# Reading expert outputs back rank by rank: reordering the end of a mixture-of-experts pipeline

## Chip, cores and metric

One core of a Trainium2 chip runs the whole kernel. The metric is the device time of one execution in microseconds; a time given for a kernel is the median of its runs, with the lowest and highest beside it. One execution is also recorded by the hardware profiler, and all rows of the trace come from that one.

## The reference, cut to what matters

The model is a layer with three residual steps on 512 tokens of width 512: attention to a masked context, causal self-attention, and a mixture of experts. Only the third concerns the change:

```python
shared = (silu(h @ shared_gate.T) * (h @ shared_up.T)) @ shared_down.T
shared = sigmoid(h @ shared_expert_gate.T) * shared
probs = softmax(h @ router.T)                     # 64 experts
top_vals, top_idx = top_k(probs, 8)
top_vals = top_vals / sum(top_vals)
for e in range(64):
    g, u = split(h @ gate_up[e].T)                # 2 x 128
    expert_out += ((silu(g) * u) @ down[e].T) * comb[:, e]
x = x + expert_out + shared                       # h = layernorm(x)
```

Every token has exactly 8 of the 64 experts. All arithmetic is fp32.

## The kernel before, in words

*Earlier stages.* Cross attention, self-attention and routing come first. The routing leaves, for each pair of token and chosen expert, the token's number, the weight and a rank: the number of chosen experts of that token with a smaller index, 0 to 7 (lines 842 to 892). So a token's eight experts, taken in the order of their index, have ranks 0 to 7. Routing also computes the shared expert's hidden products into two banks of PSUM and its silu (`ssil`), lines 903 to 953.

*Items.* An item is one expert with up to SL = 112 of its tokens. There are 64 items for the 64 experts, then item 64 for the first overflow (an expert with more than 112 tokens); PIPED = 65 items run in a software pipeline (block from line 1107). Further overflow items, `more` of them, would run one by one in a block of their own behind it; in these inputs `more` is 0: the trace shows 65 gathers and 65 scatters.

*The pipeline.* `groups` (line 1096) calls `step(q, m)` for items q*16 + m: the first group of 16 written out with 6 steps of fill ahead of it, two groups in a loop, the last group written out with 2 steps more. In the step of item n each engine works on several items, in this order:

- PE (line 1204): gate and up products of n (L1086), down product of n-1 as three products of split operands (L1093), transposes of the gathered tokens of n+2 (L1065), index product of n+5 (L1037).
- ACT (line 1176): upper part of the down weights of n+1, silu of n, scaled output `eo` of n-1 (L1191), copy of the transposed tokens of n+2.
- DVE (line 1145): `hid` of n (L1150 to L1155), lower part of the down weights of n+1 (`dn_lo`, L1160), slot numbers of n+5 (L1043, L1044), `pick_slots` of n+6 (L1031).
- POOL (line 1128): gather of the tokens of n+5 (L1048) and scatter of the outputs of n-1 (L1053), both indirect DMAs. A scatter writes each token's weighted output to row `rank * 512 + token` of the DRAM tensor `rows`; nothing is added there.
- SP (line 1109): weights of the item 16 places ahead, into the 16 `places`; the last two experts' weights were loaded long before into `last`.

At the end of the block POOL waits for all scatters (line 1142), then all engines meet at a barrier (L1106).

*The tail.* A second block (from line 1251) begins on every engine with a load of `more`, a compare and a branch over the overflow items (L1254, L1243). Then SP reads `rows` back, 8 rows for each token, into `part`, which lies over places 0 to 10. It goes by tiles of 128 tokens:

```python
for t in range(NT):
    first = ld_soon if t == NT - 1 else ld_p[t]
    sp.dma_start(part[:, t, 0:PE_ROWS], rows_of[t, :, 0:PE_ROWS]).then_inc(first, 16)
    sp.dma_start(part[:, t, PE_ROWS:TOP], rows_of[t, :, PE_ROWS:TOP]).then_inc(ld_p[t], 16)
```

PE sums ranks 0 to 3 of a tile in PSUM by products with the identity (L1369), DVE sums ranks 4 to 7 with one reduction (L1315), adds the residual (L1319) and PE's sum (L1322), and SP writes the tile out (L1274). Beside the reads, DVE forms the shared expert's hidden product (L1308), PE its four down products (L1358), and DVE adds them, gated, to the residual `xt` (L1311).

Of the kernel before, what the change touches and what calls it, by code (L numbers as in the profile page):

```python
# [5 lines left out]
ALU = mybir.AluOpType  # L6
# [16 lines left out]
def build_program(nc, x, ctx_both, mask, consts, w_qkv, w_out, w_router, w_shared, w_expert, out, tokens, rows):  # L23
# [29 lines left out]
    with ExitStack() as st:  # L53
# [903 lines left out]
        with ExitStack() as ph:  # L957
# [5 lines left out]
            pick = sbp("pick", [P, 2, NT, SL], BF16)  # L963
# [9 lines left out]
            part = flat[:, 0:NT * TOP * D].rearrange("p (t k d) -> p t k d", t=NT, k=TOP)  # L973
            shid = sbp("shid", [P, T])
            total = gathered
# [31 lines left out]
            PIPED = E + 1  # L1007

            def exists(q, m):
                return not isinstance(q, int) or 0 <= item(q, m) < PIPED  # L1010

# [10 lines left out]
            def column(eng, q, m):  # L1022

                if isinstance(q, int) and item(q, m) == E:
                    return one(eng.value_load(over_e[0:1, 0:1], min_val=0, max_val=E - 1))
                return one(item(q, m))
# [30 lines left out]
            def move(pool, what, b, u, n, done):  # L1057


                nc.gpsimd.sem_inc(pool_steps, 1)  # L1060
                what(b, u, SL).then_inc(done, 16)
# [7 lines left out]
            def of_last(q, m):  # L1069
                return isinstance(q, int) and E - LAST <= item(q, m) < E  # L1070

            def place(q, m):

                return last[:, item(q, m) - E + LAST] if of_last(q, m) else places[:, m % GROUP]
# [20 lines left out]

            def groups(eng, step, ahead):
# [9 lines left out]
            with nc.Block() as block:  # L1106
                @block.sync
                def _(sp):
                    def load(q, m, e):
# [9 lines left out]
                    for m in range(GROUP - LAST):  # L1119
                        load(E // GROUP - 1, m, one(item(E // GROUP - 1, m)))  # L1120

                    load(E // GROUP, 0, bass.ds(sp.value_load(over_e[0:1, 0:1], min_val=0, max_val=E - 1), 1))

                @block.gpsimd
                def _(pool):
                    pool.wait_ge(tokens_stored, 16)

                    def step(q, m):
                        if exists(q, m + 5):
# [3 lines left out]
                            move(pool, gather, u % GB, u, n, ld_g[u % GB])  # L1133
                        if exists(q, m - 1):
                            n, u = item(q, m - 1), (m - 1) % GROUP
                            pool.wait_ge(eo_ready, n + 1)
                            move(pool, scatter, u % EB, u, n, st_e[u % EB])
# [6 lines left out]
                def _(vec):  # L1144
                    def step(q, m):
                        if exists(q, m):
# [20 lines left out]
                        if exists(q, m + 6):  # L1167
                            n, u = item(q, m + 6), (m + 6) % GROUP
                            at_least(vec, idx_done, n - 1)
                            pick_slots(u % 2, jtab[:, one(n)], column(vec, q, m + 6)).then_inc(picked, 1)  # L1170

                    groups(vec, step, 6)

                @block.scalar
                def _(act):
                    def step(q, m):
# [26 lines left out]
                def _(pe):  # L1203
                    def step(q, m):
                        if exists(q, m):
# [3 lines left out]
                            at_least(pe, hid_ready, n * 3 - 5)  # L1209
                            gate_up(u % 2, place(q, m)).then_inc(gu_done, 1)  # L1210
                        if exists(q, m - 1):
# [3 lines left out]
                            at_least(pe, eo_ready, n - 1)  # L1215
                            down(u % 2, u % DB, 4 + u % 2).then_inc(eo_done, 1)
# [5 lines left out]
                        if exists(q, m + 5):  # L1222
# [3 lines left out]
                            index_products(u % 2, column(pe, q, m + 5)).then_inc(idx_done, 1)  # L1226

                    groups(pe, step, 6)


            ov_load, ov_picked, ov_idx_done = semp("ov_load"), semp("ov_picked"), semp("ov_idx_done")
            ov_idx, ov_gathered, ov_turned = semp("ov_idx"), semp("ov_gathered"), semp("ov_turned")
            ov_sT, ov_gu, ov_sil, ov_hid = semp("ov_sT"), semp("ov_gu"), semp("ov_sil"), semp("ov_hid")
            ov_out, ov_scaled, ov_stored = semp("ov_out"), semp("ov_scaled"), semp("ov_stored")
            sp_steps, ld_soon = semp("sp_steps"), semp("ld_soon")
            PE_ROWS = 4
            sh_hid, sh_out = semp("sh_hid"), semp("sh_out")
# [200 lines left out]
```

## Time and profile before

| what | value |
|---|---|
| median of 3 runs (lowest to highest) | 470.56 us (470.25 to 472.91) |
| profiled execution, its own time | 469.77 us |
| its span, first to last instruction | 468.1 us |
| what lies around the span | 1.67 us |
| mean granted TensorE clock | 0.923 |
| PE, DVE, ACT, POOL busy in the span | 84%, 55%, 35%, 33% |
| reads of `rows` in the tail | 8 of 1024 KB, 12.3 us median from issue to landing |

PE, DVE, ACT, POOL and SP are TensorE, VectorE, ScalarE, GpSimd and SyncE; PEld is TensorE's weight load, and a name with a q (SPq) stands for that engine's sequencer, which issues DMAs, branches and semaphore operations. L1053 is line 1053 of the kernel. A granted clock of 1.00 is 2.4 GHz, 0.50 is 1.2 GHz. A fp32 matmul has two records on PE. Where a row ends in brackets, they hold the idle time of the engine before it and what ended it; "issue" means that the engine waited for nothing that the profile shows.

### The profile page before, as it was taken

How to read it: one execution, taken by the hardware profiler on the slowest of the kernel's cores; microseconds unless marked ns; L12 is line 12 of the kernel's file. 1: busy time of each engine (PE TensorE's matmuls, PEld its weight loads, DVE VectorE, ACT ScalarE, POOL GpSimd, SP SyncE). 2: the span in 40 equal slices, each digit the busy share in tenths (PEclk: the TensorE clock that was granted, in tenths of full speed). 3: DMA queues.
4: the chain of work that ended last, by engine and by line, in shares of the span. 5: the costliest groups of instructions: out<-in, count | busy, mean ns of one | idle time of the engine just before them, and what ended most of it. 6: DMA issues, size and time to landing. Idle time of an engine off the chain costs nothing. (4 is left out here: it accounts for less than half of the span.)

```text
span 468.1 us, 9632 instructions
## 1 busy us (share of the span) xinstructions
PE 391.2 (84%) x2982; PEld 304.5 (65%) x2983; DVE 259.2 (55%) x848; ACT 166.0 (35%) x325; POOL 155.6 (33%) x181
## 2 busy tenths in 40 slices
PE   1589886699968995929999999998999999994575
PEld 1477572344437843519978989897999899993222
DVE  5211022310049636676777868686777778751397
ACT  1210111301133403504555656564556656662000
POOL 5424110000000002013555656565765656653000
PEclk9899997899986597966999999999999999998699
DMA  7989863599642001001999989898999952321794
GB/s 242 332 296 359 279 200 123 206 421 416 158 192 81 3 0 64 27 12 49 303 316 316 329 308 317 310 319 290 323 307 320 319 190 75 86 80 50 267 387 156
DMA packets 34001, 103.30 MB, mean 221 GB/s; under 512 B 8302, under 2 KB 8534, under 8 KB 33434
## 3 DMA queue, kind: packets, MB, share of 16 engines
q1 hardware_dynamic: 20986, 77.41, 46.7%
q0 software_dynamic: 12960, 25.20, 16.3%
q8 instruction: 28, 0.46, 0.4%
q14 instruction: 27, 0.22, 0.1%
HBM read 97.56 MB, written 17.01 MB: 245 GB/s over the span
## 5 line engine op out<-in xcount | busy, mean ns | idle before, releaser
L1086 PE MATMUL bank<-slotT,places 128*128 128x112 f32 x1008 | 128.9, 282 | 1.2 <-ACT slotT L1197 0.5
L1086 PEld LDWEIGHTS bank<-slotT,places 128*128 128x128 f32 x1008 | 119.4, 194 | 2.4 <-issue 0.8
L1048 POOL DMA_INDIRECT gathered<-tokens,idx x65 | 65.3, 1004 | 90.8 <-DVE idx L1044 88.1
L1053 POOL DMA_INDIRECT rows<-eo,idx x65 | 64.8, 997 | 27.5 <-issue 23.7
L1031 DVE TENSOR_SCALAR pick<-slot_no,jtab,gpos 128x112 bf16<-128x112 bf16 x260 | 62.2, 306 | 0.4 <-PEq L766 0.3
L1191 ACT ACTIVATE eo<-bank,wslot 112x512 f32<-112x512 f32 x65 | 44.7, 687 | 26.8 <-PE bank L1093 26.8
L1150 DVE TENSOR_TENSOR hid<-sil,bank 128x112 f32<-128x112 f32 x65 | 17.6, 271 | 51.2 <-ACT sil L1186 51.2
L1160 DVE TENSOR_TENSOR dn_lo<-places,dn_hi 128x512 fp32r<-128x512 f32 x63 | 44.1, 700 | 0.0
L1197 ACT ACTIVATE slotT<-bank 128x448 f32<-128x448 f32 x65 | 34.9, 536 | 17.9 <-PE bank L1065 17.9
L1065 PEld LDWEIGHTS bank<-ident,gathered 112*128 112x128 f32 x260 | 30.5, 144 | 15.8 <-DMA gathered<-tokens,idx 8.7
L1065 PE MATMUL bank<-ident,gathered 112*128 112x112 f32 x260 | 37.5, 267 | 3.6 <-DMA gathered<-tokens,idx 3.5
L1181 ACT ACTIVATE dn_hi<-places 128x512 fp32r<-128x512 f32 x63 | 39.6, 628 | 0.0
L1186 ACT ACTIVATE sil<-bank 128x112 f32<-128x112 f32 x65 | 17.1, 263 | 61.7 <-PE bank L1086 61.7
L777 POOL IOTA ci<- 128x100 int32 x1 | 0.2, 216 | 115.7 <-POOLq L526 115.7
L1093 PE MATMUL bank<-dn_hi,hid_hi 128*112 128x512 f32 x65 | 30.2, 464 | 0.5 <-DVE hid_lo L1155 0.5
L1037 PE MATMUL bank<-info,pick 128*112 128x6 bf16 (+1 forms) x260 | 23.8, 192 | 6.6 <-DVE pick L1031 6.6
L1037 PEld LDWEIGHTS bank<-info,pick 128*112 128x112 bf16 x260 | 23.9, 138 | 8.0 <-DVE pick L1031 7.9
L636 PE MATMUL bank<-xT,places 128*128 128x512 f32 x64 | 27.6, 592 | 0.0
L1093 PE MATMUL bank<-dn_hi,hid_lo 128*112 128x512 f32 x65 | 25.7, 395 | 0.0
L1093 PE MATMUL bank<-dn_lo,hid_hi 128*112 128x512 f32 x65 | 25.5, 393 | 0.0
L395 DVE SCALAR_TENSOR_TENSOR xt<-bank,gain,xt 128x512 f32<-128x512 f32 x4 | 3.0, 750 | 38.4 <-PE bank L449 38.4
L127 PE MATMUL bank<-ident,xn 128*128 128x128 f32 x48 | 11.0, 412 | 15.7 <-DVE xn L112 15.7
(191 smaller groups left out, 543.7 us busy)
## 6 DMA issues: line engine op xcount, KB each, us to landing
places<-in_w_expert SPq DMA_DIRECT2D x63, 768.0 KB, 7.7
places<-rows SPq DMA_DIRECT2D x8, 1024.0 KB, 12.3
cbuf<-in_ctx_both POOLq DMA_DIRECT2D x16, 256.0 KB, 5.2
cbuf<-in_ctx_both SPq DMA_DIRECT2D x16, 256.0 KB, 5.3
places<-in_ctx_both POOLq DMA_DIRECT2D x16, 256.0 KB, 5.8
places<-in_ctx_both SPq DMA_DIRECT2D x16, 256.0 KB, 5.5
places<-in_w_qkv SPq DMA_DIRECT2D x2, 1536.0 KB, 8.4
last<-in_w_expert SPq DMA_DIRECT2D x2, 768.0 KB, 21.7
```

Of the source, the lines that this page charges most:

```text
L636: ins = nc.tensor.matmul(bank[:, g % 4], wqkv_sb[:, k, g * P:(g + 1) * P], xT[:, k], start=(k == 0), stop=(k == KD - 1))
L1031: ins = nc.vector.tensor_scalar(pick[:, b, t], slot_no[:, 0:SL], jcol, gpos[:, t, col], ALU.add, ALU.is_equal)
L1037: ins = nc.tensor.matmul(bank[0:SL, 7, 0:NCOL], pick[:, b, t], info[:, t, col].rearrange("p a c -> p (a c)"), start=(t == 0), stop=(t == N ...
L1048: return nc.gpsimd.indirect_dma_start(gathered[0:slots, b], None, tokens, bass.IndirectOffsetOnAxis(ap=idx[0:slots, u, 0:1], axis=0), boun ...
L1053: return nc.gpsimd.indirect_dma_start(rows, bass.IndirectOffsetOnAxis(ap=idx[0:slots, u, 1:2], axis=0), eo[0:slots, b], None, bounds_check ...
L1065: ins = nc.tensor.transpose(bank[:, b, k * SL:(k + 1) * SL], gathered[0:SL, g, k * P:(k + 1) * P], ident[0:SL, 0:SL])
L1086: ins = nc.tensor.matmul(bank[:, 2 + b, half * SL:(half + 1) * SL], gate_w(w, half, k), slotT[:, b, k], start=(k == 0), stop=(k == KD - 1))
L1093: ins = nc.tensor.matmul(bank[0:SL, lead], h[:, b], w[:, d], start=(n == 0), stop=(n == 2))
L1160: nc.vector.tensor_tensor(dn_lo[:, u % DB], down_w(place(q, m + 1)), dn_hi[:, u % DB], ALU.subtract).then_inc(dn_ready, 1)
L1181: nc.scalar.activation(dn_hi[:, u % DB], down_w(place(q, m + 1)), ACT.Copy).then_inc(dn_hi_ready, 1)
L1191: nc.scalar.activation(eo[:, u % EB], bank[0:SL, 4 + u % 2], ACT.Copy, scale=wslot[:, u:u + 1]).then_inc(eo_ready, 1)
L1197: nc.scalar.activation(slotT[:, u % 2], bank[:, u % 2, 0:KD * SL].rearrange("p (k s) -> p k s", k=KD), ACT.Copy).then_inc(sT_ready, 1)
```

## The change

The tail block is gone; its work is spread over the pipeline's block.

- The overflow checks and the further overflow items (`overflow_items`) stand at the start of the pipeline's block on each engine (on DVE in step -5 behind `pick_slots` of item 0), with a third `pick` buffer and weights in `ov_w`.
- The item of the first overflow stands at place SPARE = 54, and experts 54 to 63 follow as items 55 to 64. `LAST` counts from the end of the 65 items.
- The shared expert: `shared_hidden` in DVE's step -4, `shared_down` of two tiles each in PE's steps -4 and -3 into banks 6, 3, 4, 5, `add_shared` in DVE's steps -3 to 0. PE waits for them before it writes banks 3, 4 and 5 again.
- `part` is ordered by rank. SP waits for the scatters up to item 57 + k and then reads rank k of all 512 tokens (1024 KB); rank 7 is read in two halves. No barrier stands between.
- DVE adds ranks 0 and 1 to `xt` in the steps of items 63 and 64, then 2, 4 and 6, all tiles in one instruction; PE sums ranks 3, 5 and 7 in four banks; DVE adds these, tile by tile, and SP writes `xt` out.

```diff
-            part = flat[:, 0:NT * TOP * D].rearrange("p (t k d) -> p t k d", t=NT, k=TOP)
+            part = flat[:, 0:NT * TOP * D].rearrange("p (k t d) -> p k t d", t=NT, k=TOP)
...
+            SPARE = E - TOP - 2
+            def expert(n):
+                if not isinstance(n, int) or n < SPARE:
+                    return n
+                return n - 1 if n > SPARE else None
...
             def of_last(q, m):
-                return isinstance(q, int) and E - LAST <= item(q, m) < E
+                return isinstance(q, int) and PIPED - LAST <= item(q, m) < PIPED
...
+            def rank_loads(k):
+                return ld_e[k], 16 * len([n for n in range(PIPED - LAST) if n % RING == k])
+            PE_RANKS = (3, 5, 7)
+            DVE_RANKS = (0, 1, 2, 4, 6)
+            SUM_BANK = (0, 1, 6, 7)
...
                 def _(sp):
+                    overflow_items(sp, ov_step)
...
-                    for m in range(GROUP - LAST):
-                        load(E // GROUP - 1, m, one(item(E // GROUP - 1, m)))
-                    load(E // GROUP, 0, bass.ds(sp.value_load(over_e[0:1, 0:1], min_val=0, max_val=E - 1), 1))
+                    for m in range(GROUP + 1 - LAST):
+                        load(E // GROUP - 1, m, column(sp, E // GROUP - 1, m))
+                    rows_of = rows.rearrange("(k t p) d -> k p t d", k=TOP, t=NT)
+                    sp.wait_ge(eo_done, PIPED - TOP)
+                    for k in range(TOP):
+                        stored = PIPED - TOP + k
+                        for n in range(stored - (EB - 1 if k == 0 else 0), stored + 1):
+                            sp.wait_ge(st_e[n % EB], 16 * (n // EB + 1))
+                        if k < TOP - 1:
+                            sp.dma_start(part[:, k], rows_of[k]).then_inc(rank_loads(k)[0], 16)
+                    sp.wait_ge(eo_done, PIPED)
+                    for h in range(2):
+                        half = slice(h * HALF, (h + 1) * HALF)
+                        sp.dma_start(part[:, TOP - 1, half], rows_of[TOP - 1, :, half]).then_inc(ld_last[h], 16)
+                    for t in range(NT):
+                        sp.wait_ge(y_ready, t + 1)
+                        sp.dma_start(out[t * P:(t + 1) * P], xt[:, t]).then_inc(y_stored, 16)
...
                 def _(vec):
+                    def add_rank(i):
+                        k = DVE_RANKS[i]
+                        loads_of, before_k = rank_loads(k)
+                        vec.wait_ge(loads_of, before_k + 16)
+                        if i == 0:
+                            vec.wait_ge(sh_added, NT)
+                        else:
+                            vec.wait_ge(ranked, i)
+                        nc.vector.tensor_tensor(xt[:], part[:, k], xt[:], ALU.add).then_inc(ranked, 1)
                     def step(q, m):
+                        if first(q) and m == -5:
+                            overflow_items(vec, ov_step, ov_over)
+                        if first(q) and m == -4:
+                            shared_hidden()
+                        if first(q) and -4 < m <= 0:
+                            add_shared(m + 3)
...
+                        if isinstance(q, int) and item(q, m) in (PIPED - 2, PIPED - 1):
+                            add_rank(item(q, m) - PIPED + 2)
                     groups(vec, step, 6)
+                    for i in range(2, len(DVE_RANKS)):
+                        add_rank(i)
+                    vec.wait_ge(ranked, len(DVE_RANKS))
+                    for t in range(NT):
+                        vec.wait_ge(y_done2, t + 1)
+                        nc.vector.tensor_tensor(xt[:, t], xt[:, t], bank[:, SUM_BANK[t]], ALU.add).then_inc(y_ready, 1)
...
                 def _(pe):
+                    overflow_items(pe, ov_step)
+                    def sum_ranks(t, ks):
+                        for k in ks:
+                            ins = nc.tensor.matmul(bank[:, SUM_BANK[t]], ident[:], part[:, k, t],
+                                                   start=(k == PE_RANKS[0]), stop=(k == PE_RANKS[-1]))
+                        return ins
                     def step(q, m):
...
+                        if first(q) and m in (-4, -3):
+                            shared_down(2 * (m + 4))
+                            shared_down(2 * (m + 4) + 1)
                     groups(pe, step, 6)
+                    for k in PE_RANKS[:-1]:
+                        loads_of, before_k = rank_loads(k)
+                        pe.wait_ge(loads_of, before_k + 16)
+                        for t in range(NT):
+                            sum_ranks(t, (k,))
+                    for t in range(NT):
+                        pe.wait_ge(ld_last[t // HALF], 16)
+                        sum_ranks(t, PE_RANKS[-1:]).then_inc(y_done2, 1)
```

## Rows read from the trace of the kernel before

**Rows 1.** Page, part 4: the chain that ended last, shares by line.
```profile
DMA places<-rows 3%; SPq L1270 2%; SPq L1271 1%; DVE xn L1315 1%; DVE xn L1319 0%; DVE gathered L1322 0%; SPq L1254 0%; SPq L1243 0%
```

**Rows 2.** The chain in order of time: start in us, us, what.
```profile
434.15 0.05 issue
...
434.98 0.38 SPq L1270
...
446.26 14.31 DMA places<-rows
...
465.00 0.69 DVE gathered L1322
```

**Rows 3.** Stretches: length, busy us of PE, PEld, DVE, ACT, POOL, clock, DMA share, GB/s.
```profile
213.80:217.60 3.80, 3.80 (x20) 3.80 (x20) 1.33 (x7) 0.79 (x3) 2.01 (x2) 0.50 0.21 61
...
230.00:300.00 70.00, 68.03 (x562) 60.97 (x561) 52.07 (x210) 40.45 (x84) 41.08 (x42) 1.00 0.93 317
...
415.00:427.10 12.10, 11.53 (x86) 9.95 (x85) 5.44 (x16) 6.89 (x16) 3.65 (x4) 1.00 0.15 44
...
431.00:435.00 4.00, 0.00 (x0) 0.00 (x0) 0.00 (x0) 0.00 (x0) 0.00 (x0) 0.50 0.06 17
...
445.00:460.00 15.00, 11.56 (x27) 4.78 (x26) 14.22 (x9) 0.00 (x0) 0.00 (x0) 1.00 1.02 376
```

**Rows 4.** Line 1106: POOL passes its waits for the scatters (first and last start).
```profile
L1106 POOLq COMPARE_BRANCH  x1: 41/41/41, 432.7 to 432.7; - x1
```

**Rows 5.** Timeline of POOL: scatters of items 57, 61, 62 and 64.
```profile
411.62 0.97 POOL L1053 DMA_INDIRECT rows<-eo,idx  x1 [0.30 <-issue]
...
421.83 0.94 POOL L1053 DMA_INDIRECT rows<-eo,idx  x1 [1.93 <-ACT eo L1191]
427.55 0.94 POOL L1053 DMA_INDIRECT rows<-eo,idx  x1 [4.78 <-issue]
...
430.04 0.94 POOL L1053 DMA_INDIRECT rows<-eo,idx  x1 [0.30 <-issue]
```

**Rows 6.** Line 1048, gathers to landing: 240 to 300 us, then 395 to 405 us.
```profile
DMA to landing us min/median/max: 5.6/7.1/9.1
...
DMA to landing us min/median/max: 3.0/3.1/3.9
```

**Rows 7.** Timeline of the tail: DVE and PE.
```profile
435.46 0.69 DVE L1308 TENSOR_TENSOR shid<-ssil,bank 128x512 f32<-128x512 f32 x1 [9.42 <-issue]
...
436.20 5.81 PE L1358 MATMUL bank<-wsh_sb,shid 128*128 128x512 f32 x8 [9.15 <-DVE shid L1308]
...
449.91 3.70 PE L1369 MATMUL bank<-places,ident 128*128 128x512 f32 x8 [1.72 <-DMA places<-rows]
```

**Rows 8.** Groups by form, 430 to 469 us: busy us, mean ns.
```profile
L1315 DVE TENSOR_REDUCE xn<-places 128x512 f32<-128x2048 f32 x4 | 14.7, 3679 | 2.4 <-DMA places<-rows 2.2
```

**Rows 9.** Timeline of the last two items: DVE, PE and ACT.
```profile
423.49 0.68 DVE L1160 TENSOR_TENSOR dn_lo<-places,dn_hi 128x512 fp32r<-128x512 f32 x1
...
425.21 0.27 DVE L1150 TENSOR_TENSOR hid<-sil,bank 128x112 f32<-128x112 f32 x1 [1.04 <-ACT sil L1186]
...
426.65 0.40 PE L1093 MATMUL bank<-dn_hi,hid_lo 128*112 128x512 f32 x1
...
427.09 0.69 ACT L1191 ACTIVATE eo<-bank,wslot 112x512 f32<-112x512 f32 x1 [0.79 <-PE bank L1093]
```

**Rows 10.** Timeline of the fill: DVE and PE.
```profile
206.29 0.16 DVE L1043 TENSOR_REDUCE wslot<-bank 112x1 f32<-112x3 f32 x1 [0.63 <-PE bank L1037]
...
209.31 0.53 PE L1037 MATMUL bank<-info,pick 128*112 128x6 bf16 x4 [1.26 <-DVE pick L1031]
...
213.81 3.73 PE L1086 MATMUL bank<-slotT,places 128*128 128x112 f32 x16
...
218.44 2.11 PE L1086 MATMUL bank<-slotT,places 128*128 128x112 f32 x16
```

**Rows 11.** Timeline of POOL, a steady item's gather.
```profile
404.09 1.00 POOL L1048 DMA_INDIRECT gathered<-tokens,idx  x1 [0.84 <-DVE idx L1044]
```

More of the change, by code:

```diff
@@ L1022, in column, with item_no @@
             def column(eng, q, m):
-                if isinstance(q, int) and item(q, m) == E:
+                e = expert(item(q, m))
+                if e is None:
                     return one(eng.value_load(over_e[0:1, 0:1], min_val=0, max_val=E - 1))
-                return one(item(q, m))
+                return one(e)
+            def item_no(q, m):
+                e = expert(item(q, m))
+                return one(E if e is None else e)
             def pick_slots(b, jcol, col):
@@ L1136, in step @@
                             pool.wait_ge(eo_ready, n + 1)
[L1137 removed]
+                            move(scatter, u % EB, u, st_e[u % EB])
                     groups(pool, step, 6)
@@ new lines, in ov_over, with shared_hidden, add_shared @@
+                    def ov_over(more):
+                        vec.wait_ge(ov_stored, more * 16)
+                        nc.vector.tensor_copy(slotT[:, 0, 0], slotT[:, 0, 1]).then_inc(ov_sT, 1)
+                    def shared_hidden():
+                        vec.wait_ge(sh_sil, 1)
+                        vec.wait_ge(sh_gu, 2)
+                        nc.vector.tensor_tensor(shid[:], ssil[:], bank[:, 6], ALU.mult).then_inc(sh_hid, 1)
+                    def add_shared(t):
+                        vec.wait_ge(sh_out, t + 1)
+                        nc.vector.scalar_tensor_tensor(out=xt[:, t], in0=bank[:, SH_BANK[t]], scalar=sgate[:, t:t + 1],
+                                                       in1=xt[:, t], op0=ALU.mult, op1=ALU.add).then_inc(sh_added, 1)
@@ L1209, in step @@
                             at_least(pe, hid_ready, n * 3 - 5)
+                            if first(q) and m == 1:
+                                pe.wait_ge(sh_added, SH_BANK.index(3) + 1)
                             gate_up(u % 2, place(q, m)).then_inc(gu_done, 1)
@@ L1215, in step @@
                             at_least(pe, eo_ready, n - 1)
+                            if first(q) and m - 1 < 2:
+                                pe.wait_ge(sh_added, SH_BANK.index(4 + m - 1) + 1)
                             down(u % 2, u % DB, 4 + u % 2).then_inc(eo_done, 1)
```

199 lines of the change are left out of this document (73 added, 126 removed).

## Prediction

> **What bounds the kernel now.** First I read the chain that ended last, on the page: its shares are the rows' way back from DRAM and the adds on DVE, nothing of the expert pipeline [rows 1]. The chain in order of time starts at 434.15 us, when SP leaves the pipeline's barrier, and ends with the last read of rows, which lands at 460.57, a reduction and two adds on DVE, the last of them until 465.69; the output's DMA and the end of the program take the remaining 2.4 us of 468.1 [rows 2]. Then the table by stretches: from 230 to 300 PE is busy 68.0 of 70 us, so up to the last down product, which ends at 427.05 [rows 9], the kernel is bound by PE; from 415 to 427 the DMA's share is 0.15; from 431 to 435 nothing computes; from 445 to 460 the DMA runs at 376 GB/s and is the bound [rows 3]. Then the barrier: POOL has seen every scatter land at 432.7 [rows 4], 1.45 us before SP gets on. So 41.0 us (468.1 - 427.05) lie behind the last down product, 24 of them 8.4 MB of reads that start only when all 65 scatters have landed.
>
> **What the change makes of the tail.** I keep the clock of the trace of before and add the fill's delay at the end.
>
> *When each rank can be read.* Scatters start at 411.62 (item 57), 421.83 (61), 427.55 (62) and 430.04 (64); 58, 59 and 60, 63 lie between [rows 5]. The last one has landed 2.6 us after its start (432.7 - 430.04) [rows 4, 5]. Rank 0 needs item 57, so its read is issued about 414.3; ranks 1 to 4 follow to about 424.5. Five reads of 1.05 MB at 376 GB/s (2.79 us each, 14 us) fit between 414 and 430, where gathers and scatters take 0.15 of the DMA [rows 3]. I cost them at nothing; their cover is the running items, and if it fails they join the three below, 2.79 us apiece. Before scatter 62 POOL sat idle 4.78 us with no releaser named, where scatter 61 waited 1.93 for ACT: some 2.85 us unexplained [rows 5]. The forecast keeps it: the instructions around it are the same. So rank 5 is issued at 427.55 + 2.6 = 430.2, rank 6 near 431.4, rank 7 at 432.7.
>
> *The last three reads.* The eight reads and three of the four output writes (8.39 + 0.79 MB) took from 434.98, when SP issued the first, to 460.57: 24.4 us at 376 GB/s and 1.2 us to start and land [rows 2, 3]. Three reads from 430.2: 1.2 + 3 x 2.79 = 9.6, so the second half of rank 7 is there at 439.8, the first at 438.4. Here a scatter shares the DMA with reads, which the trace of before shows only for gathers: they land in 3.1 us with no other traffic and in 7.1 under weight loads [rows 6]. So scatter 64 costs between 2.6 and 6.6 us; I take 2.6, since its packets go before most of rank 5's. With 6.6, rank 7 is issued at 436.7 and ends at 440.7: 0.9 later. The Trainium skill (DMA: Bandwidth & Descriptors, "Queues, rings and completion order") says that each DMA engine takes turns between its queues, packet by packet, which speaks for the upper end; by it the sum would be 0.9 us worse.
>
> *PE behind the reads.* Eight matmul records, four matmuls of 128x512 fp32, take 3.70 us with the granted clock at 1.00; they follow each other at 0.43, so 0.86 for one matmul [rows 3, 7]. Ranks 3 and 5 (two times four) run at about 428.4 to 431.9 and 434.3 to 437.7, beside the reads. Rank 7: tiles 0 and 1 from 438.4 to 440.1, tiles 2 and 3 to 441.8. At 1.2 GHz each is twice that: 438.4 + 4 x 1.72 = 445.3, 3.5 later. The clock had fallen to 0.50 in 431 to 435, with PE idle from 427; here its longest idle piece is 2.4 us, so I take 2.4 GHz.
>
> *DVE.* add_rank is one tensor_tensor of 128x2048 fp32, which before does not show. A 128x112 one takes 0.27 us and a 128x512 one 0.69 [rows 9, 7]: on that line 0.27 + 1936 x 1.05 ns = 2.3 us; above stands the reduction over 2048 elements, 3.68 [rows 8]. I take 2.3, by the two rows of the same operation. add_rank(0) goes into DVE's queue behind dn_lo of item 64 (ends 424.17) and ahead of that item's hid (425.21): hid waits until 426.5, 1.3 late (2.7 with 3.68) [rows 9]. The last down product and its eo follow: eo ends at 429.1 instead of 427.78 [rows 9], and with POOL's usual 0.9 after eo scatter 64 would start at 430.0, where it stands anyway behind scatters 62 and 63. So 0 while the stall stays, up to 1.3 without it. add_rank(1), ranks 2, 4 run 427.3 to 434.2, rank 6 (landed 437) to 439.4, before PE's tiles need it. Last add 0.69 behind tile 3: 441.8 + 0.07 + 0.69 = 442.6; output and end 2.4: **445.0**. That is 23.1 us before 468.1.
>
> *Gone:* the block's barrier, tensor_reduce (4 x 3.68 on DVE), the first adds and shared_down in the tail; all but the last reduction were beside the reads, and these are the 23.1, not more.
>
> **The fill.** PE's first gate_up starts at 213.81 and lasts 3.73 us at a granted clock of 0.50; the second starts at 218.44 at twice the speed [rows 10, 3]. The fill is a chain of pick on DVE, index product on PE, slot numbers on DVE; DVE waits 0.63 us in each round [rows 10]. What comes in:
> - Overflow check on DVE (load, compare, branch). In the tail it took 435.46 - 434.15 = 1.3 us [rows 2, 7]; before slot_numbers(0), 0.63 of it in the wait: +0.5. The other engines' checks stand before work that waits for DVE, SP's before loads due after 220: 0.
> - shared_hidden, 0.69, in the next wait: +0.1. It ends about 208.7.
> - Four shared_down on PE: eight records took 5.81 us, from a low clock [rows 7]. From 208.7, with index product 2 (0.53) between: 215.1. The third index product, at 209.31 before [rows 10], moves to 212.2.
> - Four add_shared at about 0.7: they fit into waits that PE now makes longer; two stand before pick(4), one before pick(5), the last before hid(0).
> - Then turn and index 3 (to 216.0), slot numbers and pick 4 on DVE (1.3 us, as PE waited 1.26 for a pick [rows 10]), index 4: gate_up(0) at 217.7 instead of 213.81. By then PE has been busy 8 us; in the tail the same four matmuls sped up on the way (5.81 us against 3.70 for four at full clock [rows 7]), so I give gate_up 2.1 us and not 3.7. It ends at 219.8 against 217.54: **+2.2**, which passes through, as PE is busy to the end.
> Bounds: the clock up from the first shared_down gives 3.5 instead of 5.8 and the chain runs on DVE, -1.2 in sum; the clock low until gate_up is over gives +5.2.
>
> **Steps without a price.** The overflow item at place 54 instead of 64 costs the same load, with its register load on PE and DVE five or six items earlier than it is used, as before. The two preloaded weights stay those of experts 62 and 63. SP has no other work behind its waits for scatters; queued behind them are only later ranks and the output.
>
> **Sum.** 468.1 - 23.1 + 2.2 = 447.2 span, 448.9 with the 1.67 us around it. The profiled run, 469.77, lies 0.8 under the median of the three, so I put the saving of 20.9 on the median: 470.56 - 20.9 = **449.6**, range of this case 447 to 452.
>
> **Rivals.**
> - *A, POOL's stall goes:* it has no cause in the trace, and new code around it may move it. Then scatter 64 starts at 430.0 behind the late hid, ranks 5 and 6 are read before, rank 7 ends at 432.7 + 1.2 + 2.79 = 436.7 and the sum is 3 us lower: 446.6. For it: of the last eight scatters (items 57 to 64) no other waits so. Against: nothing that causes it is edited.
> - *B, PE's clock low in the fill or at the end:* +3.0 (5.2 - 2.2) or +3.5, either about 453; both with the 0.9 of scatter 64 give 457. For it: the granted clock stayed at 0.50 until 217.6, though PE was busy without a break from 213.8 on [rows 3].
> - *C, the reads don't run early:* if they only start behind the last scatter, as one queue with ordered waits could make it, just the barrier goes: the last lands at 458.3, two matmuls, add and output give 463.2, with the fill 465.4, a time of 468: no change. Against: no item's weights are loaded that late and the DMA is free.
> - *D, slower:* a stall as before scatter 62, at every step written out. First and last group hold 40 steps, each grows, and each engine jumps over a body it does not run. POOL waits 0.84 us for DVE in a steady item [rows 11], the most that can hide, so a stall costs 2.85 - 0.84 = 2.0 us: from 11 stalls on the gain of 20.9 is gone, with 13 it is slower by over 1% (476). Against: before shows one in its 40 steps. The Trainium skill (Runtime: NRT & Kernel Launch, "Instruction fetch mechanics") says that a taken branch breaks the sequential fetch of instructions and can stall; no row here shows it: DVE starts 1.3 us after the barrier with the branch in between [rows 2, 7].
>
> **How the numbers follow.** Forecast 0.50, A 0.20, B 0.23, C 0.04, D 0.03. The range reaches over A, down to 445.0, and over most of B, up to 455.5, one of its two prices and the rest of the other bounds; the fill's low end (-3.4) with A would lie outside. A measurement can tell about 1% from no change. Faster by over 1% are the forecast, A and B: 0.93; C gives 0.04, D 0.03.
>
> **What would show it.** Right: row reads of ranks 0 to 4 between 416 and 433 in the new trace, the last one landing about 10 us behind scatter 62; add_rank at 2.3 us; the first gate_up about 4 us later and at twice the speed; the chain that ended last leads from POOL's scatters over SP to DMA and PE. Wrong: reads bunched behind scatter 64; a second idle piece on POOL or PE without releaser; shared_down longer than 5.8 in sum; PE idle in the steady part.

## The result, and the profile after

| what | before | after |
|---|---|---|
| median (lowest to highest) | 470.4 us (467.46 to 472.91, 4 runs) | 457.08 us (455.38 to 457.99, 4 runs) |
| ratio, 95% interval | | 0.9715 [0.9649, 0.978] |
| profiled execution, and its span | 469.77 us, 468.1 us | 456.24 us, 454.3 us |

The kernel is faster by 13.3 us, where the forecast had 20.9; 457.08 lies outside the range of 445.0 to 455.5. The place is found by splitting the span at the start of the scatter of item 61, before which nothing of the tail has an effect yet. Before, it starts at 421.83 [rows 5] and 46.3 us follow (468.1 - 421.83). Forecast were 424.0 (421.83 + 2.2) and 23.2. Measured are 423.03 and 31.3 (454.3 - 423.03). So scatter 61 came 1.0 us earlier than forecast, and the tail is 8.1 us longer.

The chain that ended last in the profile after, in order of time (start in us, us, what), leads as forecast from PE and ACT over POOL's scatters and SP's reads to PE and DVE. Against [rows 2] the barrier is gone; between scatter 64's issue (433.14) and the issue of the read of rank 7 (439.32) lie 6.16 us, where the forecast had 2.6:

```profile
424.33 0.70 ACT eo L1323
...
425.16 3.36 issue
...
428.73 0.94 POOL rows L1069
...
430.19 2.95 issue
433.14 6.16 DMA rows<-eo,idx
...
439.32 8.04 DMA places<-rows
...
447.40 3.71 PE bank L1358 x8
...
451.14 0.69 DVE xt L1295
```

POOL's timeline after, to compare with [rows 5]: the pause of 4.76 us before scatter 62 is still there, and scatters 63 and 64 hold POOL for 2.86 and 2.40 us instead of 0.94 (the rows are scatters 58, 61, 62, 63 and 64):

```profile
416.03 0.97 POOL L1069 DMA_INDIRECT rows<-eo,idx  x1 [0.30 <-issue]
...
423.03 0.94 POOL L1069 DMA_INDIRECT rows<-eo,idx  x1 [1.94 <-ACT eo L1323]
428.73 0.94 POOL L1069 DMA_INDIRECT rows<-eo,idx  x1 [4.76 <-issue]
429.98 2.86 POOL L1069 DMA_INDIRECT rows<-eo,idx  x1 [0.30 <-issue]
433.14 2.40 POOL L1069 DMA_INDIRECT rows<-eo,idx  x1 [0.30 <-issue]
```

The stretches after (columns as in [rows 3]) show when the row reads move:

```profile
414.00:418.00 4.00, 4.00 (x34) 3.73 (x34) 1.37 (x4) 2.25 (x6) 2.66 (x3) 1.00 0.56 109
418.00:422.00 4.00, 4.00 (x34) 3.64 (x32) 2.23 (x8) 2.59 (x6) 1.21 (x2) 1.00 0.82 292
422.00:426.00 4.00, 4.00 (x35) 3.85 (x34) 2.49 (x6) 2.06 (x5) 0.94 (x1) 1.00 0.31 79
426.00:430.00 4.00, 1.72 (x7) 0.70 (x5) 2.52 (x5) 1.59 (x3) 0.96 (x2) 1.00 1.00 382
430.00:434.00 4.00, 0.00 (x0) 0.00 (x0) 3.58 (x2) 0.05 (x1) 3.70 (x2) 0.53 1.05 395
434.00:438.00 4.00, 2.27 (x3) 1.17 (x4) 0.73 (x1) 0.00 (x0) 1.54 (x1) 0.50 1.06 385
438.00:442.00 4.00, 3.74 (x6) 1.20 (x4) 2.29 (x1) 0.00 (x0) 0.00 (x0) 0.69 0.91 312
442.00:446.00 4.00, 3.21 (x8) 1.44 (x8) 0.00 (x0) 0.00 (x0) 0.00 (x0) 1.00 1.01 379
```

In 418 to 422 rank 0 is read, in 422 to 426 the DMA is nearly idle (79 GB/s), and from 426 on it is full or nearly so (a share of 0.91 to 1.06). Rank 0 is issued at 416.15 and lands at 424.0. Scatter 58, issued 0.12 us earlier, needs 7.4 us to land, until 423.4, and only then are ranks 1 to 3 issued, all within a microsecond (423.45 to 424.41). Of their 3.1 MB and the 1 MB of rank 4 (428.71) about 3 MB are still to come when scatter 62 is issued at 428.73 (382 GB/s since 426). When it has landed and rank 5 is issued (435.55), rank 4 is still to come: it lands at 438.73. The reads of line 1179, ranks 0 to 6, take 6.3 to 11.2 us to land, where a landing is recorded (ranks 0 to 4):

```profile
DMA to landing us min/median/max: 6.3/8.6/11.2
```

Of POOL's line 1069 in 427 to 436 one landing is recorded, that of scatter 62:

```profile
DMA to landing us min/median/max: 6.8/6.8/6.8
```

What lies between is seen by DMA queue (packets, MB, share of 16 engines). In 429 to 433 before, with scatters alone:

```profile
q0 software_dynamic: 240, 0.45, 37.3%
```

The same stretch after, scatters 62 and 63 being issued at 428.73 and 429.98:

```profile
DMA packets 797, 1.59 MB, mean 397 GB/s; under 512 B 22, under 2 KB 22, under 8 KB 797
...
q1 hardware_dynamic: 797, 1.59, 105.0%
```

And after in 433 to 436:

```profile
q1 hardware_dynamic: 535, 1.06, 93.1%
q0 software_dynamic: 80, 0.14, 12.2%
```

In these stretches queue q0 carries the scatters, q1 the row reads. For four microseconds no packet of q0 is recorded while 797 of q1 are. The first 1.2 of the four would be empty without reads too: before, scatter 62 starts at 427.55 and has no packet until 429.0. The 2.8 us behind them, 430.2 to 433, would not:

```profile
q1 hardware_dynamic: 551, 1.10, 104.8%
```

Nor does it take full engines. Scatter 61 starts at 423.03 and has landed by 428.71, when rank 4 is issued; in 424.1 to 427 the row reads fill half of the engines' time, and again no packet of q0 is recorded:

```profile
q1 hardware_dynamic: 195, 0.40, 50.1%
```

Three scatters land within 0.6 us of a read that was issued before them or just behind them: 58 at 423.4 and rank 0 at 424.0, 62 at 435.5 and rank 3 at 435.6, 64 at 439.3 and rank 4 at 438.7. So a read slows the scatters on which the next reads wait.

### The profile page after: what moved, and what is told of

Read it like the earlier page. It is cut to its first block, busy times and chain, and to the rows that moved or that the text cites. A ratio compares the mean times of both kernels' runs of the same rounds, so it can differ in the third digit from the quotient of the medians.

```text
span 454.3 us, 9603 instructions
## 1 busy us (share of the span) xinstructions
PE 386.5 (85%) x2974; PEld 300.7 (66%) x2975; DVE 251.5 (55%) x845; ACT 166.4 (37%) x325; POOL 161.6 (36%) x181
## 4 chain that ended last, share of the span: by engine, by line
PE 29%; DMA 11%; issue 6%; DVE 4%; POOL 4%; ACT 1%; POOLq 0%; DVEq 0%; ACTq 0%
PE bank L1100 17%; DMA gathered<-tokens,idx 7%; PE bank L1107 5%; PE bank L1079 4%; DMA rows<-eo,idx 2%; POOL rows L1069 2%; DMA places<-rows 2%; PE bank L1053 2%; POOL gathered L1064 2%; PE bank L1353 1%; DVE pick L1047 1%; PE bank L1358 1%; DVE dn_lo L1275 1%; DVE hid L1265 0%; DVE hid_hi L1268 0%
## 5 line engine op out<-in xcount | busy, mean ns | idle before, releaser
L1100 PE MATMUL bank<-slotT,places 128*128 128x112 f32 x1008 | 127.2, 279 | 1.4 <-ACT slotT L1329 0.5
L1100 PEld LDWEIGHTS bank<-slotT,places 128*128 128x128 f32 x1008 | 117.5, 192 | 2.7 <-issue 1.2
L1069 POOL DMA_INDIRECT rows<-eo,idx x65 | 71.2, 1095 | 27.5 <-issue 23.7
L1079 PEld LDWEIGHTS bank<-ident,gathered 112*128 112x128 f32 x260 | 29.5, 140 | 15.4 <-DMA gathered<-tokens,idx 8.0
L1079 PE MATMUL bank<-ident,gathered 112*128 112x112 f32 x260 | 36.3, 262 | 2.2 <-DMA gathered<-tokens,idx 1.9
L1107 PE MATMUL bank<-dn_lo,hid_hi 128*112 128x512 f32 x65 | 25.6, 393 | 0.0
```

The source lines that it names most:

```text
L1069: return nc.gpsimd.indirect_dma_start(rows, bass.IndirectOffsetOnAxis(ap=idx[0:slots, u, 1:2], axis=0), eo[0:slots, b], None, bounds_check ...
L1079: ins = nc.tensor.transpose(bank[:, b, k * SL:(k + 1) * SL], gathered[0:SL, g, k * P:(k + 1) * P], ident[0:SL, 0:SL])
L1100: ins = nc.tensor.matmul(bank[:, 2 + b, half * SL:(half + 1) * SL], gate_w(w, half, k), slotT[:, b, k], start=(k == 0), stop=(k == KD - 1))
L1107: ins = nc.tensor.matmul(bank[0:SL, lead], h[:, b], w[:, d], start=(n == 0), stop=(n == 2))
```

## The experiments

All ratios are against the kernel before, on the same chip. "Tail" is the span from the start of scatter 61 to the end; it leaves out the spread of what comes before (scatter 61 starts between 419.9 and 425.4 us in these runs). It is 31.3 us in the profile after. Two theories stood at the start: *adds*, that DVE's first adds lengthen the scatters; *reads*, that row reads in the queue hold the scatters back.

**The kernel after again, and the adds behind the pipeline** (`ctl_after` is unchanged):

```diff
-                        if isinstance(q, int) and item(q, m) in (PIPED - 2, PIPED - 1):
-                            add_rank(item(q, m) - PIPED + 2)
...
+                    nc.gpsimd.memset(stats[:, 0, 0:1], 0.0).then_inc(pool_free, 1)
...
-                    for i in range(2, len(DVE_RANKS)):
+                    vec.wait_ge(pool_free, 1)
+                    for i in range(len(DVE_RANKS)):
```

> The changed kernel again, as the measure for the others of this call. Every theory: 457 us within 2, scatter 63 and 64 on POOL over 2 us each, row reads 8 to 11 us from issue to landing.

> All five rank adds on DVE wait until POOL has written the last scatter. Theory 1 (a long DVE add over two SBUF operands keeps POOL from writing its descriptors): scatter 63 and 64 take 1.0 us on POOL instead of 2.86 and 2.40, hid of item 64 is no longer 1.1 us late, rank 7 is issued 1 to 2 us earlier against scatter 62; time about 1 to 2 us below the changed kernel. Rival (the row reads themselves slow POOL): scatter 63 and 64 still take over 2 us.

Measured: 0.9668 [0.9615, 0.9721] (454.71 us, tail 30.6) and 0.9676 [0.9607, 0.9744] (454.17 us, tail 29.9). In the unchanged kernel the add of 429.76 now meets scatter 64, as POOL's timeline shows:

```profile
429.54 0.94 POOL L1069 DMA_INDIRECT rows<-eo,idx  x1 [0.31 <-issue]
430.78 2.08 POOL L1069 DMA_INDIRECT rows<-eo,idx  x1 [0.30 <-issue]
```

and DVE's, of the same kernel:

```profile
429.76 2.29 DVE L1252 TENSOR_TENSOR xt<-places,xt 128x2048 f32<-128x2048 f32 x1 [1.90 <-DMA places<-rows]
```

POOL's timeline with the adds behind its last scatter, reads being under way all the same:

```profile
427.29 0.94 POOL L1069 DMA_INDIRECT rows<-eo,idx  x1 [4.76 <-issue]
428.54 0.94 POOL L1069 DMA_INDIRECT rows<-eo,idx  x1 [0.30 <-issue]
429.78 0.94 POOL L1069 DMA_INDIRECT rows<-eo,idx  x1 [0.30 <-issue]
```

So an add does lengthen a scatter that starts beside it: in the kernel after and in this one, POOL is done 0.8 us behind the add's end (432.86 against 432.05 here), while scatter 63 above, which starts 0.22 us ahead of the add, keeps its 0.94. It is not what sets the end: POOL is quick with the late adds, and the 1 to 2 us expected of that did not come. The Trainium skill (SBUF — State Buffer, "SBUF: two separate sides") says that a VectorE instruction with two SBUF inputs and a GpSimd one that reads SBUF keep each other out of a shared port; for the scatter these rows agree, 0.94 us against 2.08 to 2.86; for the add they do not, as the one of 429.76 starts while scatter 63 is being written and takes the 2.29 us that it takes alone. The late-adds kernel ran twice more, beside later ones:

> The kernel with late adds again, as the measure for the others of this call. Every theory: 454 us within 2; scatter 62 starts 5.7 us after scatter 61; scatters 62 to 64 land 6 to 7 us after their start.

> The late-adds kernel again, as the one to compare with on this chip: 454 to 455, scatter 62 preceded by 4.7 to 4.8 us without a releaser.

0.9667 [0.9625, 0.9709] (454.68 us, tail 31.3) and 0.9684 [0.9618, 0.9751] (455.91 us, tail 30.3). The next kernels start from it.

**No read before the last scatter has landed:**

```diff
-                    sp.wait_ge(eo_done, PIPED - TOP)
+                    sp.wait_ge(eo_done, PIPED)
+                    for n in range(PIPED - EB, PIPED):
+                        sp.wait_ge(st_e[n % EB], 16 * (n // EB + 1))
```

> As the run with late adds, but no row is read before scatter 64 has landed. Theory 2 (a scatter gets no turn on the DMA engines while a row read is queued): scatters 58 to 64 land 2.6 to 3.3 us after their start, and all reads stand behind: 434 + 1.2 + 8 x 2.79 = 457.5, matmuls, adds and output 4.8 us, time about 464. Rival (scatters are slow for another reason, as more work on POOL or DRAM): they still land 6 us after their start and the time is 467 or more.

Measured: 0.9924 [0.9889, 0.9959], 466.70 us, tail 42.3. Scatter 64 starts at 430.59 and the first read is issued at 433.82, 3.2 us later: without reads a scatter lands about as quickly as before the change (2.6). The time is 2.7 us above the 464 expected; 1.1 of it is the last landing, at 458.6 instead of 457.5. The stretches show the DMA full until then:

```profile
434.00:446.00 12.00, 0.00 (x0) 0.00 (x0) 5.41 (x3) 0.00 (x0) 0.00 (x0) 0.50 0.93 321
446.00:458.00 12.00, 10.01 (x17) 4.28 (x18) 5.73 (x3) 0.00 (x0) 0.00 (x0) 0.66 1.03 378
```

Against the late-adds kernel this costs 12.5 us (466.70 - 454.17): that is what early reads are worth, with all their contention. The remaining 3.3 us under the kernel before (469.95) are what the missing barrier and the rest of the tail give, less than 1%, near the price of rival C (468).

**The same bytes in smaller reads** (from the kernel after: ranks 0 to 6 in four DMAs of a tile each):

```diff
-                            sp.dma_start(part[:, k], rows_of[k]).then_inc(rank_loads(k)[0], 16)
+                            for t in range(NT):
+                                sp.dma_start(part[:, k, t], rows_of[k, :, t]).then_inc(rank_loads(k)[0], 16)
```

> Ranks 0 to 6 are each read by four DMAs of 256 KB instead of one of 1 MB. If a scatter waits for whole DMAs ahead of it in turn, it gets a turn after a quarter of a rank: scatter 62 lands in 4 us instead of 6.8 and the time falls by 2 to 3 us. If it waits for all that is queued, however cut, or the wait has nothing to do with the reads: no change within 1 us.

Measured: 0.9678 [0.9622, 0.9734], 454.26 us, tail 31.5. Scatter 58 lands in 5.3 us, 2 us sooner than beside a whole rank 0, but scatter 62 still takes 7.4 and the time is the same as that of the unchanged kernel (454.71). Cutting the reads does not get a scatter past what is already queued.

**Rank 0 held until scatter 60 has landed:**

```diff
-                        for n in range(stored - (EB - 1 if k == 0 else 0), stored + 1):
+                        for n in range(stored - (EB - 1), stored + 4) if k == 0 else range(stored, stored + 1):
```

> As the kernel with late adds, but rank 0 is read only when scatter 60 has landed, so scatters 58 to 60 meet no row read. Theory 2 (a row read keeps scatters waiting until it is over): 58 to 60 land 2.6 to 3.3 us after their start instead of 5 to 7; ranks 0 to 3 are then issued together near the time at which ranks 1 to 3 were, so only rank 0's 2.8 us come on top: time 2 to 3 us above. Rival (the reads are bound by volume alone, the order is of no account): rank 0's early 8 us were worth nothing, or scatters stay slow: no change.

Measured: 0.974 [0.9686, 0.9793], 457.03 us, tail 32.7. Scatters up to 60 are quick again (60 starts at 419.28, and rank 0 is issued 2.9 us later), yet the time is 2.4 us longer than that of the late-adds kernel on the same chip (457.03 - 454.68), as expected, though the two intervals still overlap. Quicker scatters did not pay for a later rank 0.

**Fewer bytes under way.** Ranks 0 to 4 in quarters of 256 KB, at most two under way (`paced`); the same for ranks 0 and 1 alone (`first_paced`: PACED = 2); and at most four under way for ranks 0 to 4 (`four_way`: a quarter waits for the same quarter of the rank before):

```diff
+            PACED = 5
...
+                            for t in range(NT):
+                                j = k * NT + t
+                                at_least(sp, paced[j % 2], 16 * (j // 2))
+                                sp.dma_start(part[:, k, t], rows_of[k, :, t]).then_inc(paced[j % 2], 16)
```

> As the kernel with late adds, but ranks 0 to 4 are read in quarters of 256 KB with at most two of them under way. Theory 2 in its strong form (a scatter waits until the row queue is empty, so less queued means a shorter wait): scatters 58 to 62 land in 3 to 4.5 us. Weak form (it waits for its turn however little is queued): still 5 us and more. The time rises by 1 to 4 us, as two quarters under way move less than 376 GB/s.

> The late-adds kernel with ranks 0 and 1 alone read in quarters (256 KB each), a quarter issued only when the one two before it has landed; ranks 2 to 7 whole as before. Theory: what makes the last reads late is the gap in 422 to 426, while ranks 1 to 3 wait for scatter 58 behind rank 0's read. With scatter 58 landing in about 3.4 us the gap closes (1 MB more is read before 426) and the last read lands up to 2.8 us earlier against scatter 61: time 451.5 to 453. Rival, the pace of two quarters under way (187 GB/s where all five ranks had it) gives back what the gap held: 454 to 456.

> The late-adds kernel with ranks 0 to 4 read in quarters, each issued only when the same quarter of the rank before has landed: at most 1 MB of reads under way, where the kernel with two quarters had 0.5 MB and lost 10 us, and the one without a limit has up to 4 MB. If the landing of a scatter grows with what is queued, scatters 58 to 64 land in 4 to 5 us, and if the rate with four quarters is back near 370 GB/s, the time is 452 to 454. Rival, the rate with four under way stays under 300 GB/s: 457 to 460.

Measured: 0.9899 [0.9852, 0.9946] (464.56 us, tail 39.7), 0.9673 [0.9595, 0.9751] (455.77, tail 31.8) and 0.9665 [0.9593, 0.9737] (456.79, tail 33.6). In `paced` the scatters land sooner; two landings are recorded among those of 410 to 436, scatter 60 in 3.4 us and scatter 64 in 4.6:

```profile
DMA to landing us min/median/max: 3.4/4.0/4.6
```

but the stretches show 204 and 211 GB/s on the DMA:

```profile
414.00:426.00 12.00, 10.62 (x78) 9.05 (x77) 4.87 (x15) 6.67 (x14) 3.19 (x4) 1.00 0.67 204
426.00:442.00 16.00, 2.32 (x3) 1.18 (x4) 6.88 (x3) 0.00 (x0) 2.58 (x4) 0.51 0.74 211
```

The direction held; the price, 9.9 us against the late-adds kernel on the same chip (464.56 - 454.68), was far above the one expected. `first_paced` partly fills the gap of 422 to 426 (214 GB/s instead of 79 in the kernel after), and its stretches show less behind it:

```profile
422.00:426.00 4.00, 3.48 (x25) 2.82 (x24) 2.13 (x7) 1.88 (x4) 0.50 (x1) 1.00 0.68 214
426.00:430.00 4.00, 0.76 (x3) 0.26 (x2) 0.00 (x0) 0.71 (x2) 2.13 (x3) 0.99 0.85 283
430.00:434.00 4.00, 0.00 (x0) 0.00 (x0) 3.02 (x2) 0.00 (x0) 0.81 (x2) 0.50 0.87 261
```

So the gap alone is not the loss: 455.77 is the rival's value, and scatter 58 landed in 5.4 us, not in the 3.4 that the theory had. In `four_way` the rate stayed at 260 to 345 GB/s from 418 to 442, no landing of its scatters is recorded, and 456.79 lies just under the rival's 457 to 460. Both ratios are no different from those of the late-adds kernel (0.9667 to 0.9684). No pacing tried moves the reads forward: the last one lands 26.2 and 26.9 us behind scatter 61's start, against 24.3 to 25.0 with late adds alone.

**Half the rows:** ranks 0 to 6 are read for tiles 0 and 1 alone; their rows of tiles 2 and 3 are left out of the computation. A rank is 1 MB, so 3.7 of 8.4 MB are not read; the text of the expectation names twice both figures.

```diff
-                            sp.dma_start(part[:, k], rows_of[k]).then_inc(rank_loads(k)[0], 16)
+                            sp.dma_start(part[:, k, 0:HALF], rows_of[k, :, 0:HALF]).then_inc(rank_loads(k)[0], 16)
```

> The late-adds kernel, with ranks 0 to 6 read for tiles 0 and 1 alone; the rows of tiles 2 and 3 of these ranks are left out, so 7 MB of 16.8 MB less is read. Theory: scatters get no turn while row reads are queued, and each read waits for a scatter; with half the bytes queued scatters 58 to 64 land in 3.5 to 5 us instead of 6 to 7.4 and the last read lands some 8 us earlier: time about 446. Rival: the landing of a scatter beside any row read is 6 to 7 us whatever is queued, and only the transfer of the last rank counts, which is not changed: 452 to 454.

Measured: 0.965 [0.9597, 0.9703], 451.76 us, tail 26.8. The chain shows scatter 62 landing in 4.43 us, and scatters 63 and 64 land in 3.8 and 3.2; but scatter 61 still takes 6.0, and so does 58, judged by the issue of rank 1 (421.82):

```profile
428.49 4.43 DMA rows<-eo,idx
...
432.94 4.87 DMA places<-rows
...
437.86 8.60 PE bank L1359 x16
```

The last read lands 19.0 us after scatter 61's start instead of 24.3 in the first late-adds run: 5.3 us sooner. The last three scatters land sooner, as the theory has it; 58 and 61 miss its 3.5 to 5 us, so the landing does not simply follow the bytes queued. The 446 expected was missed too: the time lies at the rival's value, and the interval of the ratio overlaps those of the late-adds kernel. One reason is that PE becomes the bound behind the reads: its last 16 records take 8.60 us, where 8 at full clock take 3.70 [rows 7]; the granted clock is 0.65 in 438 to 442.

**POOL's pause before scatter 62.** Three places for its cause were tried. Four more gathers ahead of the pipeline (`pool4`) shift the number of transfers. A loop of POOL that ends at step 58 instead of 47 (`roll`) shortens the written-out code. And 96 semaphore increments behind the last scatter (`pad`) move the end of POOL's program away.

```diff
+                    for i in range(4):
+                        nc.gpsimd.indirect_dma_start(
+                            gathered[0:SL, 0], None, tokens, bass.IndirectOffsetOnAxis(ap=zidx[0:SL, 0:1], axis=0),
```

```diff
-                    groups(pool, step, 6)
+                    for m in range(-6, 11):
+                        step(0, m)
+                    with pool.Fori(0, E // GROUP - 1) as q:
+                        for m in range(11, 11 + GROUP):
+                            step(q, m)
+                    for m in range(11, GROUP + 2):
+                        step(E // GROUP - 1, m)
```

```diff
+                    for _ in range(96):
+                        nc.gpsimd.sem_inc(pool_steps, 1)
```

> As the kernel with late adds, with four more gathers on POOL during the routing, where POOL is idle. Theory 3 (the idle piece before scatter 62 belongs to the 128th indirect DMA of POOL, 65 gathers and 63 scatters): it moves to scatter 58, and 62 starts 2.9 us after 61; rank 5 is issued some 2.9 us earlier, time 1 to 3 us lower. Rival (it belongs to a place in the written-out code of the last group, as instructions that come late): it stays before scatter 62 at 4.8 us, no change in time.

> The late-adds kernel with POOL's loop shifted: steps -6 to 10 are written out ahead of a loop of three turns over steps 11 to 26, and only steps 59 to 65 are written out behind it (before: steps 48 to 65). If POOL's 2.85 us of waiting before scatter 62 belongs to the length of straight code behind the loop, it goes or moves: scatter 62 starts about 1.9 us after scatter 61 ends instead of 4.76, ranks 4 and 5 are read that much earlier, and the time falls by 1 to 3 us against the late-adds kernel (454.2 and 454.7), to about 452.5; by nothing if what ends last is set by scatters that get no turn behind ranks 1 to 4. Rival, the wait belongs to the work around items 60 to 62 (another engine, a semaphore, the queue): it stays 4.7 to 4.8 us before scatter 62 and the time is the same.

> The late-adds kernel with 96 semaphore increments that nobody waits for behind POOL's last scatter. If the 2.85 us of waiting lie a fixed distance ahead of the end of POOL's program, they move into the increments: scatter 62 starts 2.9 us after scatter 61 like those before it, and 64 about 2.9 us earlier. If the scatters then land as long after their issue as before (6 to 7 us), the last read and the end come 2 to 3 us earlier, about 452; if they only wait longer behind ranks 1 to 4, within 1 us of the late-adds kernel. Rival, the wait belongs to the work of items 60 to 62: scatter 62 is 4.7 to 4.8 us late as before, and the time the same.

Measured: 0.9787 [0.9729, 0.9844] (459.19 us, tail 30.5), 0.9674 [0.9624, 0.9724] (456.07, tail 30.4) and 0.9676 [0.9621, 0.973] (456.01, tail 30.9). The pause stays before scatter 62 in all three. Why `pool4` is 4.5 us slower than the late-adds kernel on the same chip is not found: its tail is no longer, and its first gather of the pipeline starts at 211.31, in that kernel at 211.06. POOL's timeline of `roll`:

```profile
429.72 0.94 POOL L1069 DMA_INDIRECT rows<-eo,idx  x1 [4.77 <-issue]
```

and of `pad`:

```profile
430.09 0.94 POOL L1069 DMA_INDIRECT rows<-eo,idx  x1 [4.76 <-issue]
```

Neither the number of transfers nor the distance from the loop or from the end decides. Nor is any packet of an instruction queue (q8, q14) recorded during the pause, in any of the 18 traces. What causes it is open.

**Rank 7 in four pieces of a tile** (256 KB instead of 512, both half of what the expectation names), on `roll` and on `pad`:

```diff
-                    for h in range(2):
-                        half = slice(h * HALF, (h + 1) * HALF)
-                        sp.dma_start(part[:, TOP - 1, half], rows_of[TOP - 1, :, half]).then_inc(ld_last[h], 16)
+                    for t in range(NT):
+                        sp.dma_start(part[:, TOP - 1, t], rows_of[TOP - 1, :, t]).then_inc(ld_last[t], 16)
```

> The same, and rank 7, the last read, comes in four pieces of one tile each with a semaphore each instead of two halves. The final products of tile 0 then wait for 512 KB instead of 1 MB. If the last read's transfer at 250 to 380 GB/s stands on the path, the first product starts up to 1 us earlier and the end moves by what the last piece allows: about 0.5 to 1 us less than the kernel with the shifted loop alone. Rival, the last piece's landing sets the end (it is the same bytes in the same queue): within 0.3 us of it.

> The same with rank 7 read in four pieces of a tile each. The end comes 0.5 to 1 us earlier than with the increments alone: with both theories right some 3 us under the late-adds kernel, about 451.

Measured: 0.9678 [0.9612, 0.9744] (453.64 us, tail 29.8) and 0.9647 [0.959, 0.9704] (454.69 us). Against the same kernels with halves (0.9674 and 0.9676) this is nothing that the intervals can tell. No version here beats the kernel after by more than its uncertainty.

## Why the prediction was wrong

**The failing steps.** From scatter 61's start to the last landing the forecast had 18.0 us (439.8 - 421.83), measured are 25.6 (448.6 - 423.03): 7.6 of the tail's 8.1. They are two terms. The same kernel run again as `ctl_after` took 454.71 us, inside the forecast's range; its tail of 30.6 us against 23.2 says that this was luck and that the same steps failed there.

- "Rank 5 is issued at 427.55 + 2.6": the landing of scatter 62 was taken from the trace of before, where nothing else runs, and was 6.8 instead of 2.6. Rank 5 is issued 12.5 us behind scatter 61's start instead of 8.4: 4.1 us. The text did bound the landing at 6.6, by the gathers under weight loads [rows 6], but applied this to scatter 64 alone, and so priced it at 0.9. Every read waits for a scatter, so the bound belonged to all eight.
- "Five reads of 1.05 MB ... I cost them at nothing": they were to be over by 430. Rank 1 landed at 429.7, ranks 2 to 4 at 432.4, 435.6 and 438.7, so rank 4 stood before rank 5. From rank 5's issue to the last landing it took 13.1 us instead of 9.6: 3.5 us. The text's own price, 2.79 apiece if the cover fails, is most of that. The cover looked free because the trace of before shows the DMA at 0.15 in these microseconds [rows 3]; free capacity did not say when a read may start.

`reads_late`, the paced kernels and `half_rows` show the mechanism from both sides: scatters land in 3.2 us without reads, 3.4 to 5.4 with two quarters under way, 2.8 to 6.0 with half the bytes, and up to 7.5 otherwise. The rule weighed in the prediction, that each DMA engine takes turns between its queues packet by packet (the Trainium skill, DMA: Bandwidth & Descriptors, "Queues, rings and completion order"), would have let a scatter through beside the reads; 0 packets against 551 in 430.2 to 433 differ from it, and here the measurement decides. What makes the scatters wait, the engines' choice or something ahead of them, the traces do not show, and reads issued from another engine's queue were not tried.

**The fill** was forecast at +2.2 and cost nothing by the second item: the second gate_up starts at 218.32 against 218.44 [rows 10]. PE after:

```profile
208.09 3.78 PE L1353 MATMUL bank<-wsh_sb,shid 128*128 128x512 f32 x4
...
211.89 1.96 PE L1353 MATMUL bank<-wsh_sb,shid 128*128 128x512 f32 x4
...
215.89 2.02 PE L1100 MATMUL bank<-slotT,places 128*128 128x112 f32 x16
...
218.32 2.02 PE L1100 MATMUL bank<-slotT,places 128*128 128x112 f32 x16
```

The first gate_up starts 2.1 us later, not 3.9, and at twice the speed, as the text had it; it ends at 217.9 instead of 219.8. The four down products took 5.74 us (5.81 taken), but began at 208.09 instead of 208.7, since DVE's overflow check, priced at 0.5, left slot_numbers(0) where it was (206.27 against 206.29), and the index product between them (0.37) ran inside them. So 1.9 of the 2.2 were gone when the first gate_up ended: the length of the chain was mis-sized. The other 0.4 did not pass through either: between the first gate_up and the second stand transposes and an index product, and these took 0.55 and 0.33 us after, 0.95 and 0.49 before. The granted clock after was 1.00 instead of 0.50 [rows 3] in this stretch:

```profile
213.80:217.60 3.80, 2.98 (x32) 2.77 (x31) 3.26 (x14) 2.01 (x4) 1.40 (x2) 1.00 0.17 45
```

**Right:** add_rank at 2.3 us (2.28 to 2.29 measured), and hid of the last item held by it until 427.49, on DVE's timeline after:

```profile
425.29 2.28 DVE L1252 TENSOR_TENSOR xt<-places,xt 128x2048 f32<-128x2048 f32 x1
427.49 0.26 DVE L1265 TENSOR_TENSOR hid<-sil,bank 128x112 f32<-128x112 f32 x1
```

The pause before scatter 62 was kept. PE in the steady part shows no idle piece above 0.9 us; scatter 0 starts at 224.75 against 224.70, and yet scatter 61 is 1.2 us later than before, which lies within the 5.5 us over which its start spreads in these runs. So that it came within 1.0 us of the forecast is luck: the +2.2 did not come, and this did. PE's last eight records ran at full clock, 3.70 us. Rank 3's ran at the low clock, 6.01 us from 435.73, after 6.4 us of idle PE where the forecast had 2.4 at most, but rank 5 came later still, so it cost nothing: rival B did not decide. Rival A's condition never came. Rival C's state is what `reads_late` makes: 466.7. Rival D's many pauses did not appear.

## What to carry to other kernels

When a DMA waits for a DMA that shares its engines, take the landing under load for every link of the chain, and not for the last link alone. A share of 0.15 in the trace of before is room for bytes, not a start time: write down the event that releases each early transfer, and what is queued ahead of that event. Early reads were worth 12.5 us here in spite of all this, and holding or pacing them never paid.

## What was not expected of the hardware

- With row reads queued, no packet of an indirect scatter is recorded for 4 us (0 against 797), and scatters landed in up to 7.5 us, against 2.6 to 3.2 quiet. One waited while the row reads filled only 50.1% of the engines' time.
- A 128x2048 fp32 add over two SBUF operands on VectorE lengthened a GpSimd scatter that started during it from 0.94 to between 2.08 and 2.86 us, until 0.8 us behind the add's end.
- Two quarter reads under way (0.5 MB) with a wait on each kept the whole DMA at 204 to 211 GB/s, against 312 to 395 with more queued (the kernel after, 426 to 446).
- GpSimd's pause of 4.76 to 4.79 us before scatter 62 is there in all 18 traces, of kernels among which three were made to shift it, and its cause is not known.
